# The mixer's two pairs of sequences run as one sequence of tiles, with shared and alternating PSUM banks

### Which function is being tuned?

```python
# condition: two scans over time, forward and backward, for numerator and denominator
ekv_t, ek_t = exp(min(k, 30)) * v, exp(min(k, 30))
a = a * decay + ekv_t                    # and the same for b with ek_t
num = nf + nb - ekv + euk * vf
den = df + db - ek + euk
base = sigmoid(r) * (num / maximum(den, 1e-8))

# mixer: 32 heads of 64, state 128, 4 taps
proj = einsum('bld,pd->blp', hidden_states, W_in)          # gate, hBC, dt
hBC = silu(causal_conv(hBC, conv_w, taps=4) + conv_b)      # xs, B, C
dt = softplus(dt + dt_bias); dA = exp(dt * -exp(A_log))
h = dA_t * h + (dt_t * x_t) B_t                            # over time, for each head
y = h C_t + D * xs
g = y * silu(gate)
g = g * rsqrt(mean(g * g) + eps) * norm_w
out = einsum('bli,di->bld', g, W_out)
```

### What does the change do?

- The first condition makes only pair 0's factor ahead of the mixer. Pair 1's factor and `h` are made inside the mixer, in pieces on VectorE, and TensorE waits for the `h` of the pair that it projects.
- The mixer's 32 tiles (2 pairs of 16) are one run of steps. Pair 1's B, C, dt and cumulated decays are made in the steps 11 to 15, while pair 0's tiles are still running. `scores`, `parts`, `neg_cum` and `dt_tok` have a copy for each pair.
- PSUM: the convolution's projections take two banks `px` in turn. Gates, transposes, the dt projection and the sums of squares share one bank `pm`, in a fixed order.
- ScalarE no longer copies the gate out of PSUM: VectorE's gate product reads `pm`. `y` is written over `py` in PSUM, and `g` is made from there.
- The mix alternates its two heads inside each block of time. The fold of the norm weights moves from GpSimd to ScalarE. The selection matrix for the decays is one column broadcast to 128, in place of 128 stored columns a head.
- VectorE's list of a step is in another order, and the pieces of the conditions are split between two places of it.

```diff
-                unit.pool(pair, pair)
+                if pair == 0:
+                    unit.pool(0, 0)
...
-            unit.scalar(1)
...
-            steps = [unit.vector(link, pair, pair) for pair in range(PAIRS)]
+            steps = unit.vector(link, 0, 0)
...
                 if pair == 0:
-                    take(steps[0], KT)
-            for pair in range(PAIRS):
-                dve.wait_ge(e0_exp, pair + 1)
-                scans = (KT if pair == 0 else 2 * KT) + KT + 1
-                take(steps[pair], scans)
-                dve.wait_ge(ev_ready, pair + 1)
-                take(steps[pair], len(steps[pair]))
-                make_h(pair)
+                    take(steps, KT)
+            dve.wait_ge(e0_exp, 1)
+            take(steps, 2 * KT + 1)
+            dve.wait_ge(ev_ready, 1)
+            take(steps, len(steps))
+            make_h(0)
...
+DT_STEP, B_STEP, C_STEP, CUM_STEP, TURN_STEP, QUERY_STEP = 11, 12, 13, 12, 14, 15
+PIECES = [4, 3, 4, 3, 3, 3, 2, 2, 2, 2, 1] + [1, 1, 1, 2, 2] + [3, 2] * 8 + [4] * 5
...
-        px, pg, py, pt = ps("px"), ps("pg"), ps("py"), ps("pt")
+
+        px = [ps(f"px{n}") for n in range(2)]
+
+        pm, py = ps("pm"), ps("py")
...
+
+        units = {1: (CondUnit(net, 0, net.cond_sems), 1),
+                 2: (CondUnit(net, 1, net.cond_sems), 0),
+                 3: (CondUnit(net, 1, net.cond_sems), 1)}
+        UNIT_START = {1: 0, 2: 12, 3: 24}
...
-        def x_bank(n):
-
-            return py if n == 1 else px
...
+        def x_bank(key):
+
+            return px[x_at(key) % 2]
...
+                pe.wait_ge(net.h_ready_mixer, i + 1)
...
+            def x_like(key):
...
+                    i, s = divmod(key, N)
+                    col = W_BCXG + (2 + 2 * s) * KT * P
+                at = x_at(key)
+                if at >= 2:
+                    pe.wait_ge(px_free, at - 1)
...
+            def gate_like(key):
...
+                pe.wait_ge(pm_free, m_at(*key))
+                project(pm, m, col, i, pm_ready)
...
-                    nc.tensor.matmul(out, sel[:, head * P:(head + 1) * P], rows, start=True,
-                                     stop=False)
+                    nc.tensor.matmul(out, sel[:, h:h + 1].to_broadcast([3 * HEADS, P]), rows,
+                                     start=True, stop=False)
...
+            def turn_x(T):
+                pe.wait_ge(xs_ready, x_at(T) + 1)
+                pe.wait_ge(pm_free, m_at(T, "x"))
                 for r in range(BB * ST):
...
-                            cols = slice(0, SEQ) if r == 0 else slice(SEQ, TRI)
+                    op = nc.tensor.transpose(pm[:, r * P:(r + 1) * P],
+                                             xs[:, T % 4, r * P:(r + 1) * P], net.ident[:])
+                op.then_inc(pm_ready, 1)
+
+            def mix(T):
+
+
+                pe.wait_ge(pm_free, m_at(T, "x") + 1)
+                pe.wait_ge(g_ready, T)
+                pe.wait_ge(decay_scaled, (T + 1) * TILE_HEADS)
+                for b in range(BB):
+                    for r in range(ST):
+                        cols = slice(0, SEQ) if r == 0 else slice(SEQ, TRI)
+                        for hh in range(TILE_HEADS):
+                            head = T * TILE_HEADS + hh
+                            rows = slice(hh * HEAD, (hh + 1) * HEAD)
                             op = nc.tensor.matmul(
                                 py[rows, b * SEQ + r * P:(b + 1) * SEQ],
-                                x_tok[:, s % 3, b * ST + r, rows],
+                                x_tok[:, T % 3, b * ST + r, rows],
                                 decays[:, head % 4, b, cols], start=(r == 0), stop=(r == ST - 1))
                 op.then_inc(y_ready, 1)
 
...
-            for i in range(PAIRS):
-                gate_like(i, -1)
-                x_like(i, 0)
-                x_like(i, 1)
-                for s in range(STEPS):
-                    if s < N:
-                        x_like(i, s + 2)
-                    if s == 1:
-                        key_query(i)
-                        turn_cum(i)
-                    if 0 <= s - LAG_HEADS < N:
-                        spread_cum(i, 2 * (s - LAG_HEADS))
-                    if s < N:
-                        gate_like(i, s)
-                    if 0 <= s - LAG_HEADS < N:
-                        spread_cum(i, 2 * (s - LAG_HEADS) + 1)
-                    if 0 <= s - 1 < N:
-                        turn_x(i, s - 1)
-                    if 0 <= s - LAG_OUT < N:
-                        project_out(i, s - LAG_OUT)
-                    if 0 <= s - LAG_Y < N:
-                        mix(i, s - LAG_Y)
-
-                pe.wait_ge(square_used, (i + 1) * N)
-                pe.wait_ge(pt_free, i * (N + 2) + N + 1)
-                nc.tensor.matmul(pt[:], net.ones[:], square_sum[:], start=True, stop=True) \
-                    .then_inc(pt_ready, 1)
+            gate_like((0, "dt"))
+            x_like((0, "b"))
+            x_like((0, "c"))
+            for T in range(STEPS + 1):
+                if T < TILES:
+                    x_like(T)
+                if T == 1:
+                    turn_cum(0)
+                    key_query(0)
+                if T == DT_STEP:
+                    gate_like((1, "dt"))
+                if T == TURN_STEP:
+                    turn_cum(1)
+                if T == QUERY_STEP:
+                    key_query(1)
+                if 0 <= T - LAG_HEADS < TILES:
+                    spread_cum(2 * (T - LAG_HEADS))
+                if T < TILES:
+                    gate_like((T, "gate"))
+                if 0 <= T - LAG_HEADS < TILES:
+                    spread_cum(2 * (T - LAG_HEADS) + 1)
+                if T == B_STEP:
+                    x_like((1, "b"))
+                if T == C_STEP:
+                    x_like((1, "c"))
+                if T == N + LAG_OUT + 1:
+                    project_out(N)
+                if 0 <= T - LAG_OUT < TILES and T != N + LAG_OUT:
+                    project_out(T - LAG_OUT)
+                if 0 <= T - 1 < TILES:
+                    turn_x(T - 1)
+                for i in range(PAIRS):
+                    if T == (i + 1) * N + LAG_OUT:
+                        sum_squares(i)
+                if 0 <= T - LAG_Y < TILES:
+                    mix(T - LAG_Y)
 
         @block.scalar
         def _(act):
-
             nc.scalar.preload_act_table_set("natural_log_exp_and_others")
             col = net.pp[0:HEADS, PP_ALOG:PP_ALOG + 1]
             nc.scalar.activation(col, col, ACT.Exp).then_inc(alog_exp, 1)
...
+            def begin_conv(key):
+                at = x_at(key)
+                act.wait_ge(px_ready, at + 1)
+
+                act.wait_ge(xs_ready, max(at - 1, 0))
+                nc.scalar.activation(conv[:, at % 2, :], x_bank(key)[:], ACT.Identity,
+                                     bias=conv_bias(key),
+                                     scale=conv_w(key, TAPS - 1)).then_inc(conv_begun, 1)
...
+            def tanh_gate(T):
+                act.wait_ge(pm_ready, m_at(T, "gate") + 1)
+                nc.scalar.activation(tanh_g[:], pm[:], ACT.Tanh, scale=0.5) \
                     .then_inc(tanh_g_ready, 1)
-                nc.scalar.activation(gate[:, s % 4, :], pg[:], ACT.Copy).then_inc(pg_free, 1)
-
...
+            def fold_norm(s):
+                act.wait_ge(net.win_loaded[chunk_of(W_OUT0)], 16)
+                rows = w[:, W_OUT0 + s * D:W_OUT0 + (s + 1) * D]
+                nc.scalar.activation(rows, rows, ACT.Copy,
+                                     scale=net.pp[:, PP_NORM + s:PP_NORM + s + 1]) \
+                    .then_inc(norm_folded, 1)
...
+            for T in range(STEPS + 1):
+                if T < TILES:
+                    begin_conv(T)
+                if T == DT_STEP:
+                    softplus(1)
+                if 0 <= T - LAG_HEADS < TILES:
+                    exp_decay(2 * (T - LAG_HEADS))
+                if T < TILES:
+                    tanh_gate(T)
+                    tanh_conv(T)
+                if 0 <= T - LAG_HEADS < TILES:
+                    exp_decay(2 * (T - LAG_HEADS) + 1)
+                for step, n in ((B_STEP, "b"), (C_STEP, "c")):
+                    if T == step:
+                        begin_conv((1, n))
+                        tanh_conv((1, n))
+                for i in range(PAIRS):
+                    if T == (i + 1) * N + LAG_OUT:
+                        make_root(i)
+                if 0 <= T - LAG_OUT < TILES:
+                    square_g(T - LAG_OUT)
+                for s in fold[:6]:
+                    fold_norm(s)
+                del fold[:6]
+                for turn, start in UNIT_START.items():
+                    if T == start + 1:
+                        units[turn][0].scalar(turn)
+
 
             nc.scalar.preload_act_table_set("exp_and_others")
...
-            pool.wait_ge(net.win_loaded[chunk_of(W_OUT0)], 16)
-            for s in range(N):
```

(145 more changed lines are left out.)

359 lines of the change are left out of this document (171 added, 188 removed).

### What does the profiler show before the change?

One profiled execution on the slowest core, in us unless ns is written; L12 is line 12 of the kernel. 1 busy time (PEld: TensorE's weight loads), 2 busy tenths in 40 slices (PEclk: granted clock), 3 DMA queues, 4 the chain that ended last, 5 costly groups with the idle time before them and its releaser, 6 DMA issues. The chain is left out here.

```text
span 1431.4 us, 14548 instructions
## 1 busy us (share of the span) xinstructions
PE 1205.8 (84%) x4614; PEld 642.3 (45%) x4614; DVE 879.5 (61%) x1359; ACT 586.1 (41%) x1732; POOL 448.0 (31%) x475
## 2 busy tenths in 40 slices
PE   0178898788887699999986998978799887997998
PEld 0033444344443444444434655643585346844443
DVE  8889987599985554245335949739741596404222
ACT  1054455354453232222224646657672485710110
POOL 2234455235555000000001735527651375500000
PEclk9999999999999799999997999989899998997999
DMA  6000000000003300000002000030000000000000
GB/s 255 22 1 1 0 1 0 1 1 0 1 1 122 158 1 0 1 1 0 33 33 114 1 1 1 1 140 0 1 1 0 0 1 1 2 0 8 0 1 29
DMA packets 4731, 33.54 MB, mean 23 GB/s; under 512 B 528, under 2 KB 912, under 8 KB 2768
## 3 DMA queue, kind: packets, MB, share of 16 engines
q1 hardware_dynamic: 4656, 32.61, 5.8%
HBM read 31.56 MB, written 1.05 MB: 23 GB/s over the span
## 5 line engine op out<-in xcount | busy, mean ns | idle before, releaser
L797 POOL TENSOR_TENSOR decays<-decays,scores 128x768 f32<-128x768 f32 x64 | 124.0, 1939 | 195.4 <-ACT decays L733 195.2
L1386 POOL TENSOR_TENSOR prob_latent<-prob_latent,inverse_latent 128x128 f32<-128x128 f32 (+1 forms) x128 | 79.0, 637 | 213.0 <-DVE inverse_latent L1376 212.6
L559 PE MATMUL pg<-h,weights 128*128 128x512 f32 (+1 forms) x136 | 66.0, 608 | 66.8 <-PEq L338 65.1
L1976 POOL TENSOR_TENSOR euk<-m,weights 128x256 f32<-128x256 f32 x80 | 91.1, 1158 | 90.7 <-DVE m L1997 79.7
L1083 PE MATMUL ph<-h,weights 128*128 128x512 f32 x256 | 116.4, 599 | 0.0
L559 PE MATMUL px<-h,weights 128*128 128x512 f32 x136 | 72.5, 659 | 38.7 <-DVE conv L868 38.5
L733 ACT ACTIVATE decays<-pcum,neg_cum 128x256 f32<-128x256 f32 (+1 forms) x256 | 87.6, 445 | 10.4 <-PE pcum L612 10.3
L1226 DVE TENSOR_TENSOR mid<-up,ph 128x512 f32<-128x512 f32 x44 | 30.2, 687 | 98.2 <-ACT up L1140 98.2
L1140 ACT ACTIVATE up<-ph 128x512 f32<-128x512 f32 x44 | 26.3, 597 | 140.6 <-PE ph L1083 140.6
L705 ACT ACTIVATE tanh_x<-conv 128x512 f32<-128x512 f32 x36 | 22.5, 630 | 145.4 <-DVE conv L868 145.3
L868 DVE SCALAR_TENSOR_TENSOR conv<-px,pp,conv 128x510 f32<-128x510 f32 (+2 forms) x102 | 74.9, 735 | 10.8 <-ACT conv L698 8.4
(11 more groups left out here) (321 smaller groups left out, 2905.6 us busy)
## 6 DMA issues: line engine op xcount, KB each, us to landing
weights<-in_w_mixer SPq DMA_DIRECT2D x2, 2048.0 KB, 17.8
weights<-in_w_moe SPq DMA_DIRECT2D x2, 1536.0 KB, 7.8
moe_rest<-in_w_moe SPq DMA_DIRECT2D x2, 1536.0 KB, 13.2
weights<-in_w_gqa SPq DMA_DIRECT2D x1, 3072.0 KB, 9.9
weights<-in_w_gqa SPq DMA_DIRECT2D x1, 2048.0 KB, 14.4
weights<-in_w_moe SPq DMA_DIRECT2D x1, 1920.0 KB, 8.5
weights<-in_w_mixer SPq DMA_DIRECT2D x1, 1536.0 KB, 12.1
weights<-in_w_moe SPq DMA_DIRECT2D x1, 1152.0 KB, 11.8
```

The costliest lines, as they stand in the source:

```text
L559: op = nc.tensor.matmul(out[0:m, :], w[:, col + k * m:col + (k + 1) * m], net.h[:, ds(i * PAIR + k * TOK, TOK)], start=(k == 0), stop=(k = ...
L797: nc.gpsimd.tensor_tensor(decays[:, head % 4], decays[:, head % 4], scores[:], ALU.mult).then_inc(decay_scaled, 1)
L1386: op = nc.gpsimd.tensor_tensor(self.prob[:, slot, cols], self.prob[:, slot, cols], self.inverse[:, slot, t:t + 1].to_broadcast([P, P * (t ...
L1976: op = nc.gpsimd.tensor_tensor(out[:, :, s, :], src[:, :, 1 - s, :], sin[:, None, s, :].to_broadcast([P, 4, HALF]), ALU.mult)
```

### How fast was the old version?

| | |
|---|---|
| time, median of 3 runs | 1435.62 us |
| the profiled execution, time | 1433.16 us |
| its span | 1431.4 us |
| TensorE (PE) busy | 1205.8 us (84%) |
| VectorE (DVE) busy | 879.5 us (61%) |
| ScalarE (ACT) busy | 586.1 us (41%) |
| GpSimd (POOL) busy | 448.0 us (31%) |
| mean granted clock of TensorE | 0.953 |

### What was expected?

VectorE's list bounds the mixer, TensorE close behind: 351.4 us left after 43 us, less 8.5, is 343; at 93% busy 369 us, plus 5 for the drain, ends at 417 instead of 463. 1435.6 - 46 gives about 1389 us, range 1368 to 1412.

### Faster or slower?

The edit saved 3.7% of the run time.

The kernel takes 1382.26 us (median of 4 runs, 1379.82 to 1383.6) where it took 1434.88 us before: a ratio of 0.9631, with a 95% interval of 0.9608 to 0.9653, or 52.6 us less. The forecast was 1389 us.

What follows compares the result with a forecast made beforehand.

Steps and rivals of the forecast that it cites:

- 93% busy: Mixer after 43 us: VectorE's 343 us of work, packed a little above the middle stretch's 91%, takes 369 us.
- the early start: Start of the mixer: about 24 us of TensorE's idle start moves under the second half of the condition.
- Nothing else leaves VectorE's list: VectorE's mixer work: only the gate product gets cheaper, 1014 to 747 ns, 8.5 us less, leaving 343 us after 43 us.
- TensorE's work was taken as unchanged: Mixer: TensorE keeps 331 us and needs 90% of the same 369 us, nearly shown by the middle stretch's 86%.
- the two px banks: Convolution's projections: two banks take away most of the 38.5 us that TensorE waited for the convolution; gains overlap, not added.
- The strongest way to the other side: Mixer steps: bank pm's chain lifts a step from about 12 to 14 us, kernel about 1452 us; slower given 0.05.

### Why was the prediction right, and where its steps were wrong?

The time was forecast as 1389 us (1368 to 1412) and measured as 1382.3 us. The forecast said that VectorE's list bounds the first stages, that it keeps nearly all its work, and that it would run at 93% busy once TensorE starts early and the border between the pairs is gone, so that the mixer ends at 417 us and not at 463. It ended near there (the last update of the residual stream begins at 416.2 us, before at 467.0), but by another sum. The direction and the early start were right; that the number came out within 7 us is in good part luck, as two errors of over 30 us cancelled.

**The main cause.** The gain of 52.6 us has no single cause; it is a sum of parts, of which three were measured one by one. With pair 1's condition back ahead of the mixer the kernel took 1397.2 us, so the early start is worth 15 us. With the gate product and y back in SBUF (and the copy of the gate back on ScalarE) it took 1397.4 us: 15 us. With the mix's two heads one after the other it took 1391.9 us: 10 us. With all three put back it took 1422.6 us, so they add up to 40 us, about three quarters of the gain. The last 12.5 us are left for the rest of the change together, above all the one run over both pairs with its shared bank and its order of VectorE's work; they were not taken apart. What the parts do is to start TensorE earlier and to shorten the lists of both engines: up to the mixer's end VectorE is busy for 344.4 us and not 390.0, and TensorE for 310.2 and not 331.4.

**The early start was right in kind, and its net worth was less than it seemed.** TensorE's first projection moved from 65.1 to 39.2 us, 26 us where the forecast named about 24. But VectorE does the same condition inside the mixer, and only 15 us are kept.

**The step that failed: "Nothing else leaves VectorE's list."** The forecast took 8.5 us off, for the gate product read from PSUM. VectorE's busy time up to the mixer's end fell from 390.0 to 344.4 us, 45.6 us less. The gate product fell by 10.6 us (1014 to 680 ns, below the 747 assumed), g by 2.9, the tile's silu product by 3.6, the conditions' scans by 19.0, and their other sums and products by some 15 (these sum to 52 us, against which others grew a little). The 1014 ns were no property of SBUF: in the kernel before the same product took 0.68 us when it did not begin behind an instruction of GpSimd, and 1.86 us on the mean in the 9 of 32 cases in which it did. With y alone put back into SBUF, g took 1036 ns and the kernel 1390.0 us; with GpSimd's product then cut to one column of each block, g took 819 ns and one of the scans went from 1024 to 734 ns. So a product that reads PSUM is out of GpSimd's way, and with two such products the part was worth 15 us of the time. The scans still read SBUF, and fell because fewer of them begin behind an instruction of GpSimd: 29 of 64 before, 14 of 64 after. Which part of the new order does that is not shown in full; with the early start, the mix's order and both products put back the scans took 66.7 us in all, against 81.4 before and 62.4 after, so most of it comes from the rest of the change. With all pieces at the end of the step instead of half in its middle the kernel lost 8 us, but through waits on TensorE.

The Trainium skill, "SBUF — State Buffer", Who interferes with whom, says that a VectorE instruction with two SBUF inputs contends with a GpSimd instruction that reads SBUF, and that one with at most one SBUF input, outside the two-port modes, doesn't. The traces agree: the products with two SBUF inputs go from 819 to 1036 ns with GpSimd's large product there, and the reciprocal, with one, stays at 922 to 924 ns.

**The second step that failed: TensorE's work was taken as unchanged.** The forecast kept 331 us for TensorE and overlooked the new order of the mix. Alternating the two heads, which write different halves of the partitions, took a tile's mix from 2.22 to 1.52 us, and TensorE's busy time up to the mixer's end to 310.2 us. The sum also went by VectorE alone. But in 12 of 31 steps after the change TensorE has no idle time, and with the mix's order put back alone these steps went from 8.35 to 9.05 us, the whole 0.7 us. So there TensorE's list sets the pace, and not VectorE's, which is busy for 36.6 of 41.7 us in five such steps.

The Trainium skill, "TensorE: Matmul & The Clock Gate", Part 3, The mechanism, says that small matmuls at different tile positions of the array can run at the same time. This trace agrees: the matmuls of the two heads start 6 to 7 ns apart in pairs, and the mix keeps TensorE busy for 52.0 us in place of 71.1, with the same 512 instructions.

**The third: 93% busy.** After 43 us VectorE was busy for 310.6 of 369 us, 84%, and TensorE for 306.4, 83%. The border did not go away: the five steps that make pair 1's B, C, dt and decays take 78.7 us where five others take 47.9, and cost 30.9 us where the border cost 38.4. In the first of them, which takes 15.7 us, dt's softplus takes ScalarE out for two table loads, and the tile's decays wait behind it. From the timeline of the kernel after:

```profile
162.91 0.63 ACT L772 ACTIVATE cum<-cum 32x512 f32<-32x512 f32 x1 [3.73 <-DVE cum L921]
163.56 1.28 ACT L774 ACT_TABLE_LOAD   x1
164.85 0.63 ACT L774 ACTIVATE cum<-cum 32x512 f32<-32x512 f32 x1
165.50 1.28 ACT L793 ACT_TABLE_LOAD   x1
166.79 1.35 ACT L793 ACTIVATE decays<-pcum,neg_cum 128x256 f32<-128x256 f32 x4
...
168.66 0.69 DVE L963 SCALAR_TENSOR_TENSOR gate<-tanh_g,pm 128x512 f32<-128x512 f32 x1 [5.79 <-ACT tanh_g L778]
```

VectorE stands idle for 5.79 us behind the gate's tanh. In another of the five VectorE is busy for 17.5 of 19.1 us, so there it is the added work itself. The granted clock in these five steps is 0.85, against 0.97 in the 16 behind them; how the 30.9 us divide between these was not tested. So two errors of the sum stood against each other: 32 us too much work (343 against 310.6), and too dense a packing of it. The measured work at 93% would have ended the mixer near 382 us, and the forecast work at 84% near 456 us.

**The fourth: the two px banks.** TensorE waited 38.5 us for the convolution in the kernel before, and the forecast counted on most of it. The wait fell to 1.6 us, but with one bank the kernel took 1380.0 us, a ratio of 0.9631 like that of the full change: it waited 16.4 us there, and less for the shared bank. A wait that another wait replaces is worth nothing.

**The strongest way to the other side did not come.** The shared bank does chain the gate's projection, its product, the transposes and the product with dt, and TensorE waits for it: 14.2 us for the product with dt and 14.8 us for the gate product in the whole mixer. But steps ran at 9.57 us outside the five middle ones, not at 14. The 12 us from which this rival started were too many as well: inside a pair a step took 10.0 us before.

### What carries over to other kernels?

Before giving VectorE's products the price of a row, look in the timeline for what GpSimd does beside them: if the same instruction takes 0.68 us in one step and 1.90 in the next, look which of the two began first; an input in PSUM, or a place ahead of GpSimd's instruction, can be worth far more than the mean shows. Where two small matmuls write different halves of the partitions, let them alternate. And when work is moved into a pipelined stretch to start another engine earlier, count the start less what the stretch then grows: here 26 us earlier was worth 15.

### What did the runs show of the hardware that was not expected?

- The mix of a tile (fp32, 64 output partitions a head, 16 instructions in the trace) takes 2.22 us of TensorE's time with each head's eight in a row and 1.52 us with the heads alternating.
- A product or scan of VectorE with two inputs in SBUF that began behind an instruction of GpSimd ended 0.54 to 0.55 us behind that instruction's end in 46 of 48 cases in the first stages of the kernel before. One that began ahead of it took its usual time, 0.68 us for the gate product and 0.67 to 0.73 us for a scan.
- VectorE's scan of 256 columns took 734 ns on the mean with GpSimd nearly off SBUF, and 1024 ns with GpSimd's product of 768 columns running twice a step.
- A stationary operand that is one column broadcast to 128 costs what 128 stored columns do: the bf16 matmuls of the decays' spread take 396 ns each for 512 columns, before 400.
